# Attention with float32r query and key parts in 32-row tiles, the mask moved from TensorE to VectorE and GpSimd, and a half-batch pipeline

### What is the reference?

```python
q, k = rms_norm(q), rms_norm(k)               # 16 query heads, 4 key heads, head size 8
q, k = apply_rotary_emb(q), apply_rotary_emb(k)
q = q * q_gain
scores = einsum('bqhd,bkhd->bhqk', q, repeat(k, 4)) * scale
scores = where(causal, scores, -inf)
y = einsum('bhqk,bkhd->bqhd', softmax(scores), repeat(v, 4))
return ternary_linear(rms_norm(y), w_proj)    # x = x + attention(layernorm(x))
```

### What does the change do?

Query and key are cut into a float32r high part and the rest, stacked in 32 rows a head: for the query high, high, low; for the key high, low, high; row 24 holds the maximum. Four key heads share the 128 partitions, and a matmul works on the 32 rows of one of them. Query heads are laid out so that a set of four, one for each key head, is one transposed tile. The two mask matmuls are gone: VectorE adds the mask as it takes the maximum, one instruction for each head and query tile, and GpSimd sets the masked exponentials to zero, after which the value matmuls may start. The scores of a set come in six pieces instead of five. GpSimd also takes the normalisation of x and the rotation; the roots come from ScalarE by logarithm and exponential and are refined on GpSimd. The maxima are placed twice a batch, for two sets at a time, 14 slots ahead of the scores. Query, key and value tiles have three buffers instead of two; the projected rows (qkv) have one instead of two. The loop is unrolled.

```diff
-                qn = t_("qn", [P, TPB, NH, HS], BF16)
-                kn = t_("kn", [P, TPB, NKV, 2, HS], BF16)
-                qt = [t_(f"qt{i}", [P, NH // 2, SEQ], BF16) for i in range(2)]
-                kt = [t_(f"kt{i}", [P, 2 * NKV, SEQ], BF16) for i in range(2)]
+                qn = t_("qn", [P, TPB, NH, RG], F32R)
+                kn = t_("kn", [P, TPB, NKV, RG], F32R)
+                qt = [t_(f"qt{i}", [P, REP, SEQ], F32R) for i in range(3)]
+                kt = [t_(f"kt{i}", [P, SEQ], F32R) for i in range(3)]
...
+                grp = lambda g: slice(RG * g, RG * (g + 1))
+                MAX = [(3, g, i, 1) for i in range(2) for g in range(NKV)] + [(2, g, i, 1) for i in range(2) for g in range(NKV)] +\
+                      [(1, g, 0, 2) for g in range(NKV)] + [(0, g, 0, 2) for g in range(NKV)]
...
                 SCORES = [
                     [(0, 0, 0), (1, 0, 512)], [(2, 0, 0), (3, 0, 512)],
-                    [(0, 1, 0), (0, 3, 384), (1, 1, 512), (1, 3, 896)], [(2, 1, 0), (2, 3, 384), (3, 1, 512), (3, 3, 896)],
-                    [(0, 2, 0), (1, 2, 256), (2, 2, 512), (3, 2, 768)],
+                    [(0, 3, 0), (1, 3, 512), (0, 1, 128), (1, 1, 640)], [(2, 3, 0), (3, 3, 512), (2, 1, 128), (3, 1, 640)],
+                    [(0, 2, 0), (1, 2, 512)], [(2, 2, 0), (3, 2, 512)],
                 ]
...
+                    for at in range(-LEAD, SLOTS + PERIOD):
+                        q, c = divmod(at, NS)
...
+                        if (at + 2) % (2 * NS) == 0 and 0 <= (at + 2) // (2 * NS) < HALVES * BATCH:
+                            jobs.append(("place", (at + 2) // (2 * NS)))
+                        if 0 <= at < SLOTS:
+                            jobs.append(("scores", q, c))
+                        for m in (2 * (at + LEAD), 2 * (at + LEAD) + 1):
+                            if m < NALL:
+                                jobs.append(("maximum", m))
+                        if 1 <= q <= SETS * BATCH and c < TPB:
+                            jobs.append(("values", q - 1, c))
...
# GpSimd
+                        def scores(q, c):
+                            if c == NS - 2:
+                                return
+                            pool.wait_ge(A["exp_made"], NS * q + c + 1)
+                            at = pm[q % 2][:, min(c, NS - 2), :]
...
+                            pool.affine_select(out=diag, in_=diag, pattern=pattern, base=0, channel_multiplier=-1,
+                                               compare_op=ALU.is_ge, fill=0.0).then_inc(A["masked"], 1)
...
# ScalarE
-                            act.copy(qn[:, :, :, o:o + HD], r_[part][:, :, 0:NH, :]).then_inc(A["qn_made"], 1)
+                            act.activation(ms[:, 0, :], ms[:, 1, :], ACT.Ln).then_inc(A["logs_made"], 1)
+                            act.wait_ge(A["logs_made"], b + 1)
+                            act.activation(ms[:, 2, :], ms[:, 0, :], ACT.Exp, scale=-0.5).then_inc(A["roots_made"], 1)
...
+                            act.copy(qn[:, :, :, n * HD:(n + 1) * HD], rot[:, :, 0:NH, :]).then_inc(A["q_high"], 1)
...
# VectorE
-                            dve.tensor_reduce(negm[:, t, h:h + w], src, AX, ALU.max, negate=True).then_inc(A["m_reduced"], 1)
+                            for n in range(w):
+                                at = 2 * g + i + n
+                                last = dve.tensor_tensor_reduce(
+                                    out=unread[:, m % 2, n * keys:(n + 1) * keys], in0=ps[:, BX + m % 2, n * keys:(n + 1) * keys], in1=causal[:, SEQ - keys:SEQ],
+                                    scale=-1.0, scalar=-MASKED, op0=ALU.add, op1=ALU.min, accum_out=negm[:, half, t, at:at + 1])
+                            last.then_inc(A["m_reduced"], 1)
...
# TensorE
-                            for i in range(w):
-                                head = h + i
-                                pe.matmul(bank[:, i * keys:(i + 1) * keys], qt[p][:, head // 2, t * P:(t + 1) * P],
-                                          kt[p][:, 2 * j + head % 2, 0:keys], start=True, stop=False)
-                                mm = pe.matmul(bank[:, (i + 1) * keys - P:(i + 1) * keys], ident_b[:], mask_qk[:],
-                                               start=False, stop=True)
+                            for n in range(w):
+                                mm = pe.matmul(ps[:, BX + m % 2, n * keys:(n + 1) * keys],
+                                               qt[b % 3][grp(g), 2 * half + i + n, t * P:(t + 1) * P], kt[b % 3][grp(g), 0:keys],
+                                               start=True, stop=True)
...
-                                pe.matmul(out_, kt[p][:, 2 * j + r % 2, k * P:(k + 1) * P], qt[p][:, 2 * j + r // 2, k * P:SEQ],
-                                          start=True, stop=False)
-                                mm = pe.matmul(out_[:, 0:P], ident_b[:], mask_kq[:], start=False, stop=True)
+                                mm = pe.matmul(ps[:, bank + r % 2, o % 512:o % 512 + SEQ - k * P], kt[b % 3][grp(r), k * P:(k + 1) * P],
+                                               qt[b % 3][grp(r), i, k * P:SEQ], start=True, stop=True)
...
+                            pe.wait_ge(A["masked"], NSEL * q + KEY_MASKS[i])
```

More of the change, by code:

```diff
@@ L43 @@
 MASKED = -1e30
-HS = 64
-NEG_ROW = 32
+RG = 32
+NEG_ROW = 24
 SEG = SHT
@@ L1025, in attention @@
                 xat = t_("xat", [P, SEQ])
-                qkv = [t_(f"qkv{i}", [P, TPB, QKV]) for i in range(2)]
+                qkv = t_("qkv", [P, TPB, QKV])
                 sq = t_("sq", [P, TPB * HK, HD])
@@ L1055, in attention @@
                 SC = float(1.0 / np.sqrt(np.float32(HD)))
-                GROUPS = NKV
-                MAX = [(t, h, n, P * (t + 1)) for g in range(GROUPS) for t, n in enumerate((4, 2, 1, 1))
-                       for h in range(REP * g, REP * (g + 1), n)]
+                SETS, HALVES = REP, 2
+                grp = lambda g: slice(RG * g, RG * (g + 1))
+                MAX = [(3, g, i, 1) for i in range(2) for g in range(NKV)] + [(2, g, i, 1) for i in range(2) for g in range(NKV)] +\
+                      [(1, g, 0, 2) for g in range(NKV)] + [(0, g, 0, 2) for g in range(NKV)]
@@ L1061, in attention @@
                 NM = len(MAX)
+                NALL = HALVES * BATCH * NM
                 SCORES = [
                     [(0, 0, 0), (1, 0, 512)], [(2, 0, 0), (3, 0, 512)],
[2 rows of a table removed]
[2 rows of a table added]
                 ]
                 NS = len(SCORES)
-                WHERE = {(r, k): (c, o) for c, lot in enumerate(SCORES) for r, k, o in lot}
-                KEY_ORDER = (0, 1, 3, 2)
-                def order():
[L1077 to L1111, removed]
-                    return jobs
@@ L1114, in attention @@
[L1114 to L1135, removed]
@@ L1136, in attention @@
-                ORDER = order()
[L1138 to L1148, removed]
-                        for u in range(2):
-                            turn(2 * ii + 1 + u, (1 + u) % 2)
-                        if mine:
-                            mine.leave((BATCH - 4) // 2)
-                    for i in range(BATCH - 3, BATCH + 1):
-                        turn(i, i % 2)
+                NSEL = 5
@@ new lines, in attention @@
+                KEPT = {(r, k): (c, o) for c, lot in enumerate(SCORES[:4]) for r, k, o in lot}
+                KEPT.update({(r, 2): (4, 256 * r) for r in range(NKV)})
+                KEY_ORDER, KEY_MASKS = (0, 1, 3, 2), (2, 4, 4, 5)
+                LEAD = 14
+                SLOTS = 2 * SETS * BATCH * NS // 2
+                PERIOD = SETS * NS
+                PREPARE = {
+                    0: [("norm_x",)], 2: [("turn_x",)], 3: [("project", 0)], 4: [("project", 1)], 5: [("keep_v",), ("square",)],
+                    6: [("mean_square",)], 7: [("norm",)], 8: [("rotate", 0)], 9: [("rotate", 1)], 10: [("rotate", 2), ("rotate", 3)],
+                    11: [("rotate", 4)], 12: [("high_q", 0), ("high_q", 1), ("stack_k",)], 13: [("low_q",)], 15: [("turn_k",)],
+                    16: [("turn_q", 0)], 17: [("turn_q", 1)], 18: [("turn_q", 2)], 20: [("turn_q", 3)],
+                }
@@ new lines, in order @@
+                def order():
+                    jobs = [(job[0], 0, *job[1:]) for u in sorted(PREPARE) for job in PREPARE[u] if job not in (("keep_v",), ("turn_q", 2), ("turn_q", 3))]
+                    for at in range(-LEAD, SLOTS + PERIOD):
+                        q, c = divmod(at, NS)
+                        if at == -LEAD + 1:
+                            jobs += [("keep_v", 0), ("turn_q", 0, 2), ("turn_q", 0, 3)]
+                        if (at + 2) % (2 * NS) == 0 and 0 <= (at + 2) // (2 * NS) < HALVES * BATCH:
[7 more added lines that the diff above has]
+                            jobs.append(("values", q - 1, c))
+                            if c == TPB - 1:
+                                jobs.append(("keep_o", q - 1))
+                        if 1 <= q <= SETS * BATCH and c == NS - 1:
```

(185 more changed lines are left out.)

325 lines of the change are left out of this document (128 added, 197 removed).

### What does the profiler show before the change?

How to read it: one execution, slowest core, us unless ns; L and a number is a source line. 1 busy time by engine, 2 the same in 40 slices (tenths; PEclk the granted TensorE clock), 3 DMA queues, 4 the chain that set the end, 5 groups by cost and what they waited for, 6 DMA issues and landing times. The chain is left out here.

```text
span 1077.7 us, 18448 instructions
## 1 busy us (share of the span) xinstructions
PE 942.1 (87%) x6627; PEld 679.6 (63%) x6627; DVE 714.8 (66%) x1423; ACT 580.9 (54%) x959; POOL 383.7 (36%) x366
## 2 busy tenths in 40 slices
PE   3999898799953769999989999999699989959998
PEld 2667688699732445555555555554366668959985
DVE  5437686488496887787777887682243685738856
ACT  3444256477313447867666767747344433637742
POOL 2200377677312106161515341000130007767760
PEclk9999999799985789999999999999889989979999
DMA  7150222231320000000000000000113223222118
GB/s 208 40 176 5 87 75 55 68 100 39 109 72 1 1 1 1 2 1 2 3 3 2 2 2 2 2 2 2 50 40 114 71 42 99 55 61 87 59 40 237
DMA packets 79756, 54.40 MB, mean 50 GB/s; under 512 B 13360, under 2 KB 72368, under 8 KB 79408
## 3 DMA queue, kind: packets, MB, share of 16 engines
q1 hardware_dynamic: 73072, 41.25, 13.0%
q0 software_dynamic: 5120, 10.82, 3.4%
q10 hardware_dynamic: 1472, 1.12, 0.4%
HBM read 32.85 MB, written 20.19 MB: 49 GB/s over the span
## 5 line engine op out<-in xcount | busy, mean ns | idle before, releaser
L756 DVE TENSOR_TENSOR h<-ps,silu 128x512 f32<-128x512 f32 (+1 forms) x256 | 150.7, 589 | 202.5 <-ACT silu L486 199.3
L486 ACT ACTIVATE silu<-ps 128x512 f32<-128x512 f32 (+1 forms) x256 | 132.7, 518 | 279.7 <-PE ps L913 279.3
L1371 DVE TENSOR_REDUCE a_negm<-ps 128x1 bf16<-128x384 f32 (+3 forms) x352 | 217.8, 641 | 67.8 <-PE ps L1465 65.1
L1276 ACT ACTIVATE a_pm<-ps 128x1024 f32<-128x1024 f32 x160 | 164.1, 1028 | 78.1 <-PE ps L1486 76.4
L1463 PE MATMUL ps<-a_kt,a_qt 128*128 128x384 bf16 (+3 forms) x512 | 138.1, 312 | 18.0 <-DVE a_negm L1371 16.1
L1484 PE MATMUL ps<-a_qt,a_kt 128*128 128x384 bf16 (+3 forms) x512 | 116.7, 302 | 8.6 <-DMA a_qt<-a_nmt 4.7
L763 DVE TENSOR_TENSOR h_lo<-h,h_hi 128x320 fp32r<-128x320 f32 (+1 forms) x176 | 114.6, 651 | 0.0
L1463 PEld LDWEIGHTS ps<-a_kt,a_qt 128*128 128x128 bf16 x512 | 51.3, 101 | 95.3 <-DVE a_negm L1371 64.8
L913 PE MATMUL ps<-xgthi,whi 128*128 128x320 f32 x256 | 82.0, 320 | 23.9 <-POOL wlo L409 23.9
L1465 PE MATMUL ps<-mask_qk,ident_b 128*128 128x128 bf16 x512 | 100.6, 226 | 0.0
L1500 PE MATMUL ps<-a_pm,a_v 128*32 128x512 f32 (+3 forms) x1024 | 95.5, 444 | 1.1 <-ACT a_yt L1264 1.1
(11 more groups left out here) (236 smaller groups left out, 1949.2 us busy)
## 6 DMA issues: line engine op xcount, KB each, us to landing
routed_rows<-zero SPq DMA_DIRECT2D x16, 512.0 KB, 5.9
first<-routed_rows SPq DMA_DIRECT2D x20, 256.0 KB, 4.9
xn_rows<-xn SPq DMA_DIRECT2D x16, 256.0 KB, 2.4
wraw<-rg SPq DMA_DIRECT2D x16, 256.0 KB, 2.6
wraw<-ru SPq DMA_DIRECT2D x16, 256.0 KB, 3.0
wraw<-rd SPq DMA_DIRECT2D x16, 256.0 KB, 3.7
wraw<-routed_rows SPq DMA_DIRECT2D x12, 256.0 KB, 4.6
x<-x_in SPq DMA_DIRECT2D x4, 512.0 KB, 9.7
```

Of the source, the lines that this page charges most:

```text
L486: act.activation(s_[:, n % 2, 0:width(n)], ps[:, 2 * (n % 2), 0:width(n)], ACT.Silu).then_inc(S["silu_made"], 1)
L756: dve.tensor_tensor(h_[:, n % SPLITS, 0:w], ps[:, 2 * (n % 2) + 1, 0:w], s_[:, n % 2, 0:w], ALU.mult)\
L1276: act.activation(pm[j % 2][:, c, :], ps[:, bank:bank + 2, :].rearrange("p b c -> p (b c)"), ACT.Exp, scale=SC).then_inc(A["exp_made"], 1)
L1371: dve.tensor_reduce(negm[:, t, h:h + w], src, AX, ALU.max, negate=True).then_inc(A["m_reduced"], 1)
```

### What were the times without the change?

| | before |
|---|---|
| time, median of 3 (lowest, highest) | 1077.91 us (1077.47, 1078.0) |
| the profiled execution: time, span | 1079.55 us, 1077.7 us |
| PE / VectorE (DVE) / ScalarE (ACT) / GpSimd (POOL) busy | 942.1 / 714.8 / 580.9 / 383.7 us |
| first VectorE maximum, last start of one | 354.7 us, 730.3 us |
| first exponential, last start of one | 396.3 us, 762.9 us |
| mean granted TensorE clock | 0.943 |

### What was expected?

No engine full: TensorE and VectorE co-limit in lockstep, a batch 42 to 43 us instead of 48. Eight batches save 40 to 48 us, lead-in and tail some 5 more, less waits: 1077.9 - 46 gives 1032 us, range 1000 to 1080.

### Faster or slower?

New time over old: 1.0665, so slower.

| | before | after |
|---|---|---|
| time, median | 1077.69 us (4 runs) | 1151.47 us (4 runs, 1139.58 to 1154.7) |
| ratio, 95% interval | | 1.0665 [1.0589, 1.0741] |
| span of the profiled execution | 1077.7 us | 1149.0 us |
| mean granted TensorE clock | 0.943 | 0.805 |
| PE / DVE / ACT / POOL busy | 942.1 / 714.8 / 580.9 / 383.7 us | 1004.9 / 671.2 / 555.1 / 465.2 us |

A forecast was written before the change was run, and what follows sets the result against it.

The forecast's parts named there:

- TensorE to fall to 35 to 38 us a batch: Steady part of attention: without the mask matmuls TensorE falls to 35 to 38 us of a batch of about 48 us.
- What the mask matmuls cost: Attention scores and maxima: mask matmuls fill 24 us a batch as recorded; half, 12 us, is what TensorE gets back.
- The 5 to 6 us a batch that the forecast counted in the end: Attention: a batch takes 42 to 43 us instead of 48, 40 to 48 us over eight batches.
- 31 us of maxima a batch: VectorE in attention: 64 maxima instructions instead of 44, 31 us a batch instead of 27.6; VectorE stays near 37 us.
- GpSimd's zeroing of the masked exponentials: GpSimd in attention: twenty zeroing passes at 1.04 us for 512 columns, about 17 us; GpSimd some 30 us.
- the rival that was named: Attention: fused add-and-maximum or GpSimd's zeroing costs half again more; batch 51 us, kernel about 1098 us; slower overall 0.18.
- The shorter lead-in: Before and after attention's steady part: lead-in and tail shrink, some 5 us more, part given back for waits on placed rows.

### Why was the prediction wrong?

Forecast were 1032 us and a gain of 46; measured were 1151.5 us and a loss of 74.

**The main cause: the clock of TensorE with the new score matmuls.** The forecast took TensorE to fall to 35 to 38 us a batch and never asked whether it would hold its clock; it was at full clock, 2.4 GHz, in the steady part before. After, it was granted 0.64 to 0.76 of that there, and in one stretch of 36 us, busy for 35.1, only half. The new score matmuls use 32 of the 128 rows of TensorE's array (one row group), and between them stand value matmuls and transposes on 128 rows. With the score matmuls put back to 128 rows by zero-padded key tiles, and little else changed, the mean granted clock of the run rose from 0.805 to 0.932 and the time fell from 1151.5 (runs from 1139.6 to 1154.7) to 1100.2 us: some 51 of the 74 us. The new form costs this by way of the clock, not by itself: the same run of 18 matmuls (six for scores, eight for values, four transposes) took 4.06 us at half clock, but 2.37 us at full clock in the changed kernel and 2.52 us at full clock with 128-row score matmuls.

What about the form lowers the clock is known only in part. Measured by themselves, behind attention and with nothing to wait for, 32-row matmuls of a single row group, all into one bank, fell to half clock, while those of two row groups in turn into two banks, and plain 128-row ones, kept full clock. A mixture of one 32-row and one 128-row matmul in turn ran at half clock too, one matmul at a time, 0.68 us for 512 columns; its 32-row matmuls were all of one row group. With a small 128-row matmul put ahead of each score matmul of the changed kernel, whose row groups take turns, TensorE was at half clock in nearly all of attention (0.51 over 850 us, busy for 842 of them). So either pattern can cost the clock; which of them does it in the changed kernel, where pairs and fours of 32-row matmuls stand between others, stays open. The Trainium skill, "TensorEngine Tiling (Array Packing)", Key Properties, says that changing the tiling mode drains TensorE; the mixture, one matmul at a time, agrees. The Trainium skill, "TensorE: Matmul & The Clock Gate", Part 1, tells of a clock that falls after TensorE has idled; in the run of one row group it fell with TensorE busy without a gap.

The clock is less than half of the miss, though: of the 119 us between forecast and outcome, 51 came back with the 128-row score matmuls, and the other 68 stood in that version too, at nearly full clock. The next two points are about those.

**What the mask matmuls cost was over-sized.** The forecast gave them half of their recorded durations, 12 us a batch. Left out of the kernel before, they gave back 36.9 us, 4.6 us a batch. The trace could have told: a mask matmul and a 512-column score matmul start 0.27 us before the next pair, and the mask matmul is 0.05 us of that, though it is recorded as 0.22. The 5 to 6 us a batch that the forecast counted in the end lie near these 4.6, so this term alone would not have put it far out. (From the rows that it names, its terms give 33 us for TensorE and 35 for VectorE, not 35 to 38 and 37; nothing hangs on that.)

```profile
480.17 0.22 PE L1486 MATMUL ps<-mask_kq,ident_b 128*128 128x128 bf16 x1
480.22 0.38 PE L1484 MATMUL ps<-a_qt,a_kt 128*128 128x512 bf16 x1
480.44 0.22 PE L1486 MATMUL ps<-mask_kq,ident_b 128*128 128x128 bf16 x1
```

**float32r was taken to cost what bfloat16 costs.** Even at nearly full clock (0.93 to 0.99 from 430 to 630 us), with 128-row score matmuls, a batch took 51.2 us, against 41.2 in the kernel before without mask matmuls ((727.6 - 397.6) / 8). TensorE was busy for 44.8 of these us (175.09 of 200 us) in the one and 36.7 (177.89 of 200) in the other, so 8 of the 10 us are TensorE's own. The same four score matmuls, 1,024 columns together, take 0.70 us to the next start in the float32r kernel (first pair of lines) and 0.43 us in the bfloat16 one (second pair), both on 128 rows and at full clock (a line shows the shape of the first of its matmuls; two of the four have 384 columns and two 128):

```profile
513.86 0.87 PE L1462 MATMUL ps<-a_qt,a_kt 128*128 128x128 f32 x4
514.56 0.51 PE L1441 MATMUL ps<-a_kt,a_qt 128*128 128x384 f32 x2
...
487.78 0.60 PE L1482 MATMUL ps<-a_qt,a_kt 128*128 128x384 bf16 x4
488.21 0.33 PE L1463 MATMUL ps<-a_kt,a_qt 128*128 128x384 bf16 x1
```

The float32r weights load in 197 and 193 ns, the bfloat16 ones in 101 and 98, 128 times a batch:

```profile
L1441 PEld LDWEIGHTS ps<-a_kt,a_qt 128*128 128x128 f32 x512 | 88.6, 197 | 46.3 <-DVE a_negm L1353 38.1 <-ACT a_qt L1273 1.1 <-issue 0.2
...
L1462 PEld LDWEIGHTS ps<-a_qt,a_kt 128*128 128x128 f32 x512 | 75.5, 193 | 59.8 <-DMA a_qt<-a_nmt 23.3 <-ACT a_pm L1298 17.3 <-issue 16.1
```

That it is the load time which makes the difference is argued from these rows; no run changed the type alone. The Trainium skill, "TensorE: Matmul & The Clock Gate", Weight-path perf modes, has the fast weight load off where the input is FP32; it does not name float32r, whose rows here would fit. That TensorE waited for the maxima to be placed twice a batch is not what is left: placed two slots earlier, the 128-row version stayed at 1.0227 of the time before, against 1.0195.

**VectorE and GpSimd were sized well and did not matter.** Forecast for VectorE were 31 us of maxima a batch; the instructions took 689, 555, 421 and 287 ns, as forecast, and 86 ns more to read the accumulator, 33.8 us in all ((226.1 + 43.9) / 8). GpSimd's zeroing of the masked exponentials took 10.9 us a batch (87.2 / 8) instead of 17. So the rival that was named, one of these at half again its price, is not what happened; that its time, 1098 us, lay on the right side is luck. The shorter lead-in was real and larger than the 5 us given to it and the tail: the first exponential came 26 us earlier.

### What carries over to other kernels?

Before a matmul is cut down to fewer rows, look at what it does to TensorE's clock: here a form that saves array space lost the clock, and cost more than the work it saved; in strict alternation with full-height matmuls it lost the overlap too. Price a matmul by the distance between starts in the time line, not by its recorded duration, and a float32r one from its own rows, not from bfloat16 ones. The cheapest test is to pad the operands with zeros back to 128 rows and read the granted clock.

### What did the runs show of the hardware?

Matmuls on 32 rows from two row groups in turn, into two banks, ran at 116 ns each for 512 columns, against 0.23 us for the 128-row form (64 from 847.3 to 862.0 us), both at full clock. The Trainium skill, "TensorE: Matmul & The Clock Gate", Part 3, says that tiles of different row groups run concurrently; this agrees. A single row group, into one bank, took 0.36 us a matmul (23.1 / 64), its clock falling to half on the way, though TensorE was never idle.

In the changed kernel ScalarE loaded a table 16 times in attention, two a batch at 1283 ns, one at its logarithm and one at its exponential; ScalarE had room for it. The Trainium skill, "ScalarE: Activation LUTs", Table sets: the hidden batching unit, counts a logarithm followed by an exponential as one table load; the trace differs.
